# Summing the eight factor ranks by accumulating transfers issued by GpSimd

## The edit

The factors lie in memory by column block, half of the rows, and rank. SyncE loads rank 0 of each of the four parts (two column blocks, two halves) into slots 0 and 1 of `stage`, by a plain transfer of 0.5 MB. GpSimd then issues, for ranks 1 to 7, a transfer of 0.5 MB per part that adds into the same bytes; each waits for the one before it on that part. The additions on GpSimd (`fours`), VectorE (`twos`) and TensorE (`ranks`) are gone. The issues of a rank (`gather`) stand in GpSimd's list between its quantising steps (`less`).

```diff
 POOL_ORDER = """
-    less.c0 less.c1 less.c3 less.c4 less.c5 fours.4 less.x3 fours.5 less.x4 fours.6 less.x5 fours.7
-    less.x6 fours.8 less.x7 fmax.0 fours.9 bias.0 fours.10 bias.1 fours.11 bias.2 fours.12 bias.3
-    fours.13 bias.4 fours.14 bias.5 fours.15 bias.6 fmax.1 bias.7
+    gather.1 less.c0 gather.2 less.c1 gather.3 less.c3 gather.4 less.c4 gather.5 less.c5 gather.6 less.x3
+    gather.7 less.x4 less.x5 less.x6 less.x7 fmax.0 bias.0 bias.1 bias.2 bias.3 fmax.1 bias.4 bias.5 bias.6
+    bias.7
 """
 TENSOR_ORDER = """
-    ranks.0 ranks.1 chunk.0 third.0 chunk.1 third.1 chunk.2 third.2 chunk.3 third.3 third.4 chunk.4
-    third.5 chunk.5 third.6 chunk.6 chunk.7 third.7 ranks.2 product.3 ranks.3 turn.0 product.4 turn.1
+    chunk.0 third.0 chunk.1 third.1 chunk.2 third.2 chunk.3 third.3 third.4 chunk.4
+    third.5 chunk.5 third.6 chunk.6 chunk.7 third.7 product.3 turn.0 product.4 turn.1
...
+            for cb in range(CB):
+
+                wait_used(len(REST) - ST + cb)
+                for h in range(HALVES):
+                    sp.dma_start(f_sum(cb, h), fac[cb, h, 0]).then_inc(f_first[cb][h], 16)
...
-            def add_ranks(f):
-
-                po.wait_ge(*f_arrival(f))
-                s = f_slot(f)[0]
-                po.tensor_tensor(s[:, 0:D], s[:, 0:D], s[:, D:2 * D], ALU.add).then_inc(f_pooled, 1)
+            def add_rank(r):
+
+                for cb in range(CB):
+                    for h in range(HALVES):
+                        po.wait_ge(f_first[cb][h], 16)
+                        if r >= 2:
+                            po.wait_ge(f_added[cb][h], 16 * (r - 1))
+                        po.dma_start(f_sum(cb, h), fac[cb, h, r], accum_op=ALU.add).then_inc(f_added[cb][h], 16)
...
                 k, n = PIECES[cb][p]
-                if (cb, p) == (0, 0):
-                    act.wait_ge(f_summed, PE_F)
-                else:
-                    act.wait_ge(f_done, cb * KT + k + n - PE_F)
+                for h in range(k // HK, (k + n - 1) // HK + 1):
+                    act.wait_ge(f_added[cb][h], 16 * (RANK - 1))
                 i = cb * NP + p
```

More of the change, by code:

```diff
@@ L35 @@
 BW = OWN // CB
-NF = CB * KT
 ST = 4
@@ L65 @@
 NP = len(PIECES[0])
-PE_F = PIECES[0][0][1]
+HALVES = 2
+HK = KT // HALVES
 SCALAR_ORDER = """
@@ L81 @@
     floor.c0 round.c0 floor.c1 round.c1 round.c2 floor.c3 less.c2 round.c3 round.c4 floor.c5 round.c5
[L82 to L86, removed]
+    floor.c7 round.c6 round.c7 less.c6 round.x3 less.c7 round.x4 add.0 round.x5 floor.x6
+    inverse.0 round.x6 add.1 round.x7 add.2 inverse.1 add.3 low.0 add.4 ftop.0
+    low.1 inverse.2 fscale.0 add.5 inverse.3 flow.00 flow.01 flow.02 low.2 inverse.4
+    result.00 add.6 low.3 add.7 inverse.5 result.01 low.4 inverse.6     result.02 result.03 low.5 inverse.7 ftop.1 result.04 low.6 fscale.1 result.05 flow.10 low.7
     flow.11 result.06 flow.12 result.07 result.10 result.11 result.12 result.13 result.14 result.15
@@ L102 @@
 FFN_SEQ = [tuple(int(d) for d in w.split('.')[1]) for w in TENSOR_ORDER.split() if w.startswith('second')]
-F_DVE = [int(w.split('.')[1]) for w in VECTOR_ORDER.split() if w.startswith('fours')]
 def run_order(order, steps):
@@ L183, in build @@
         st_in = [sem(f"st_in{s}") for s in range(RING)]
-        hl_in = [sem(f"hl_in{s}") for s in range(2)]
-        fo_in = [sem(f"fo_in{s}") for s in range(OWN_U)]
+        f_first = [[sem(f"f_first{cb}{h}") for h in range(HALVES)] for cb in range(CB)]
+        f_added = [[sem(f"f_added{cb}{h}") for h in range(HALVES)] for cb in range(CB)]
         sum_done, dev_done, max_done, cabs_done = (sem(n) for n in ("sum_done", "dev_done", "max_done", "cabs_done"))
@@ L201, in build @@
         ffn_done, res_done, out_done = sem("ffn_done"), sem("res_done"), sem("out_done")
-        f_summed, f_pooled, f_fours, f_half, f_done, f_abs = (
-            sem(n) for n in ("f_summed", "f_pooled", "f_fours", "f_half", "f_done", "f_abs"))
+        f_abs = sem("f_abs")
         ftop_ready, fmax_ready, fs_ready, fhi_done, flo_done = (
@@ L227, in c_tile, with f_sum @@
             return tile('c', c)
[L231 to L242, removed]
+        def f_sum(cb, h):
+            return stage[:, cb, h * HK * BW:(h + 1) * HK * BW]
         def f_sums(cb, p):
             k, n = PIECES[cb][p]
-            if (cb, p) == (0, 0):
[L248 to L252, removed]
+            return stage[:, cb, k * BW:(k + n) * BW].rearrange("p (k n) -> p k n", k=n)
         def product(t):
@@ L305, in _ @@
                     sp.dma_start(biasb[:, :], bias.partition_broadcast(P)).then_inc(bias_in, 16)
[L307 to L322, removed]
-                    else:
-                        sp.wait_ge(flo_done, 1 + sum(k <= before for k, _ in PIECES[0][1:]))
-                sp.dma_start(f_slot(f)[0], fac[f]).then_inc(f_arrival(f)[0], 16)
+            for cb in range(CB):
+                wait_used(len(REST) - ST + cb)
+                for h in range(HALVES):
+                    sp.dma_start(f_sum(cb, h), fac[cb, h, 0]).then_inc(f_first[cb][h], 16)
             for g in range(CB * TB):
@@ L387, in add_bias @@
                 po.tensor_tensor(xo[:, t, 0:OWN], xo[:, t, 0:OWN], biasb[:, :], ALU.add).then_inc(biased, 1)
-            run_order(POOL_ORDER, {'less': quantise, 'fours': add_ranks, 'fmax': factor_max, 'bias': add_bias})
+            run_order(POOL_ORDER, {'less': quantise, 'gather': add_rank, 'fmax': factor_max, 'bias': add_bias})
         def dev_out(s):
@@ L661, in low_n @@
                 dve.tensor_tensor(nT[:, t, 1, :], ps_t[:, :], nT[:, t, 0, :], ALU.subtract).then_inc(lo_done, 1)
[L663 to L678, removed]
             def factor_top(cb):
@@ L707, in result @@
                     .then_inc(res_done, 1)
-            run_order(VECTOR_ORDER, {'floor': floor_offset, 'round': round_y, 'less': subtract, 'fours': add_fours, 'twos': add_twos,
-                                     'ftop': factor_top, 'fscale': factor_scale, 'flow': low_factors, 'add': add_att,
+            run_order(VECTOR_ORDER, {'floor': floor_offset, 'round': round_y, 'less': subtract, 'ftop': factor_top, 'fscale': factor_scale, 'flow': low_factors, 'add': add_att,
                                      'inverse': ln_scale, 'low': low_n, 'result': result})
@@ L730, in attend @@
                                  wq[:, k, h * H:(h + 1) * H], start=(k == 0), stop=(k == KT - 1))
[L732 to L741, removed]
             def attend_chunk(k):
@@ L796, in ffn @@
                 last.then_inc(ffn_done, 1)
-            run_order(TENSOR_ORDER, {'ranks': sum_factors, 'chunk': attend_chunk, 'third': attend_third, 'product': attention,
+            run_order(TENSOR_ORDER, {'chunk': attend_chunk, 'third': attend_third, 'product': attention,
                                      'turn': transpose_n, 'second': ffn})
@@ L804 @@
     "c_own": [OWN_U, P, UNIT * D], "c_rest": [REST_U, P, UNIT * D],
-    "mask": [1, D], "fac": [NF, P, RANK * BW], "bias": [OWN],
+    "mask": [1, D], "fac": [CB, HALVES, RANK, P, HK * BW], "bias": [OWN],
 }
@@ L826 @@
         others = [o for o in range(BATCH) if o != b]
-        f = factors[:, order, own].reshape(RANK, KT, P, CB, BW).transpose(3, 1, 2, 0, 4)
+        f = factors[:, order, own].reshape(RANK, HALVES, HK, P, CB, BW).transpose(4, 1, 0, 3, 2, 5)
         in_maps.append({
@@ L834 @@
             "mask": np.ascontiguousarray(mask[b][:, order]),
-            "fac": np.ascontiguousarray(f).reshape(NF, P, RANK * BW),
+            "fac": np.ascontiguousarray(f).reshape(CB, HALVES, RANK, P, HK * BW),
             "bias": np.ascontiguousarray(bias[own]),
```

## The program it belongs to

```python
def _fp8_quant_dequant(x):
    scale = 448.0 / max(amax(|x|), EPS)           # one scale for the whole tensor
    return float8_e4m3(clip(x * scale)) / scale
x = x + einsum('bmk,bkn->bmn', qdq(layernorm(x)), qdq(ctx)) + mask   # attention part, 4 x 1024 x 1024
mixed = einsum('btd,rde->bte', layernorm(x), factors) / sqrt(8) + bias   # factors: 8 x 1024 x 1024
x = x + mixed
```

## Baseline

| | |
|---|---|
| time, median of 3 | 277.39 us (276.41 to 278.92) |
| profiled execution, span of the slowest core | 276.8 us (its time is the span; cores 270.5 to 276.8 us) |
| VectorE busy | 210.4 us, 76% |
| ScalarE busy | 141.5 us, 51% |
| TensorE busy | 121.8 us, 44% |
| GpSimd busy | 109.7 us, 40% |
| DMA | 53.34 MB, mean 193 GB/s |

### One profiled run, no edit

One profiled execution on the slowest core, in us unless ns is written; L12 is line 12 of the kernel. 1 busy time (PEld: TensorE's weight loads), 2 busy tenths in 40 slices (PEclk: granted clock), 3 DMA queues, 4 the chain that ended last, 5 costly groups with the idle time before them and its releaser, 6 DMA issues.

```text
span 276.8 us, 2208 instructions; the slowest of 8 cores (270.5 to 276.8 us)
## 1 busy us (share of the span) xinstructions
PE 121.8 (44%) x704; PEld 86.8 (31%) x704; DVE 210.4 (76%) x249; ACT 141.5 (51%) x219; POOL 109.7 (40%) x63
## 2 busy tenths in 40 slices
PE   0000234352000000860085296619960659698996
PEld 0000233232000000640021052415430548577885
DVE  0386589986997999464499999999949999865121
ACT  3989399898993220051467715156843055761000
POOL 1000957880000012000988687873059694201000
PEclk9999999999999999995559977968996588999999
DMA  7999999999999999991026444120000970110211
GB/s 238 290 327 244 356 352 331 286 323 352 356 323 326 350 342 347 347 347 39 0 60 245 152 152 152 36 116 0 4 0 14 328 283 21 38 40 19 78 38 57
DMA packets 9514, 53.34 MB, mean 193 GB/s; under 512 B 1056, under 2 KB 3104, under 8 KB 3360
## 3 DMA queue, kind: packets, MB, share of 16 engines
q1 hardware_dynamic: 9504, 53.22, 57.1%
HBM read 51.12 MB, written 2.10 MB: 192 GB/s over the span
## 4 chain that ended last, share of the span: by engine, by line
DVE 42%; DMA 16%; issue 15%; PE 12%; SPq 7%; ACT 3%; POOL 2%; POOLq 1%; ACTq 1%; DVEq 0%
DMA stage<-x_rest 12%; PE ps_f L794 11%; DVE cmx L525 8%; DVE ctxo L571 5%; DMA stage<-c_rest 4%; DVE stage L676 4%; DVE dscr L557 4%; DVE xnT L571 4%; DVE xo L644 3%; SPq L302 3%; SPq L296 3%; DVE sqm L530 2%; DVE stage L678 2%; DVE xnT L661 2%; DVE ctxo L565 2%
## 5 line engine op out<-in xcount | busy, mean ns | idle before, releaser
L719 PE MATMUL ps_t<-ident,nbuf 128*128 128x128 f32 x128 | 25.7, 368 | 63.3 <-POOL nbuf L354 28.9
L794 PE MATMUL ps_f<-f_hi,xnT 128*128 128x256 f16 x256 | 45.3, 280 | 15.8 <-DVE f_lo L698 11.6
L719 PEld LDWEIGHTS ps_t<-ident,nbuf 128*128 128x128 f32 x128 | 21.1, 193 | 67.4 <-issue 64.3
L729 PE MATMUL ps_att<-wq,xqT 128*128 128x512 bf16 x112 | 31.3, 434 | 20.4 <-POOL wq L276 18.1
L530 DVE TENSOR_REDUCE sqm<-ps_att 128x1 f32<-128x1024 f32 x22 | 26.3, 1216 | 14.9 <-ACT ps_att L414 14.9
L794 PE MATMUL ps_f<-f_lo,xnT 128*128 128x256 f16 x128 | 35.8, 280 | 0.0
L276 POOL TENSOR_TENSOR xqT<-dscr,xnT 128x1024 bf16<-128x1024 f32 x8 | 20.1, 2515 | 31.0 <-DVE xnT L571 19.3
L794 PEld LDWEIGHTS ps_f<-f_hi,xnT 128*128 128x128 f16 x256 | 25.8, 101 | 20.5 <-issue 15.3
L739 PE MATMUL ps_f<-f_hi,ident 128*128 128x256 f32 x16 | 6.6, 602 | 45.1 <-DMA f_hi<-fac 45.1
L729 PEld LDWEIGHTS ps_att<-wq,xqT 128*128 128x128 bf16 x112 | 11.9, 109 | 38.2 <-POOL wq L276 19.9
L440 ACT ACTIVATE dscr<-ctxo,sc 128x1024 f32<-128x1024 f32 x6 | 6.8, 1140 | 31.1 <-DVE sc L551 22.0
(11 more groups left out here) (115 smaller groups left out, 337.7 us busy)
## 6 DMA issues: line engine op xcount, KB each, us to landing
stage<-x_rest SPq DMA_DIRECT2D x8, 1024.0 KB, 25.6
stage<-c_rest SPq DMA_DIRECT2D x8, 1024.0 KB, 13.3
stage<-fac SPq DMA_DIRECT2D x8, 1024.0 KB, 10.9
ctxo<-fac SPq DMA_DIRECT2D x6, 1024.0 KB, 5.4
xo<-x_own SPq DMA_DIRECT2D x4, 1024.0 KB, 10.8
ctxo<-c_own SPq DMA_DIRECT2D x4, 1024.0 KB, 28.9
xqT<-x_rest SPq DMA_DIRECT2D x4, 1024.0 KB, 23.8
xqT<-c_rest SPq DMA_DIRECT2D x4, 1024.0 KB, 14.0
```

Source lines behind the costliest of these rows:

```text
L719: last = pe.transpose(dst[:, k * P:(k + 1) * P], src[:, k * P:(k + 1) * P], ident[:, :])
L729: return pe.matmul(product(t)[0][:, h * H:(h + 1) * H], xqT[:, t, k * P:(k + 1) * P], wq[:, k, h * H:(h + 1) * H], start=(k == 0), stop=(k ...
L794: last = pe.matmul(dst, nT[:, t, s, k * P:(k + 1) * P], ff[:, cb, k, :], start=(k == 0 and i == 0), stop=(k == KT - 1 and i == len(parts) ...
```

## Measured

The edit cost 2.9% of the run time.

| | before | after |
|---|---|---|
| time, median of 4 (range) | 277.1 us (276.41 to 278.92) | 285.8 us (283.36 to 285.99) |
| ratio of the times | | 1.029, 95% interval 1.024 to 1.034 |
| profiled execution, span of the slowest core | 276.8 us | 284.1 us |
| VectorE busy | 210.4 us | 176.4 us |
| GpSimd busy | 109.7 us | 97.3 us |

A forecast was written before the change was run, and what follows sets the result against it. VectorE was taken to bound 160 to 250 us, TensorE the last 44. Sums at 201 us, first block near 221, sixteenth ending at 264, store near 267 gave 266 us, 80% range 249 to 290.

The forecast's parts named there:

- VectorE paces 160 to 250 us: VectorE is busy nearly all of that time; pairwise additions of the factors are 6% of the span, some 17 us.
- the attention rows, held until about 196 us, follow just in time: Attention rows, held by the last transfer rounds, are freed at once about 196 us by a less loaded VectorE.
- The adding transfers take 65 us for 14.7 MB, from 136 to 201 us: GpSimd's 28 adding transfers: 42 us at 352 GB/s, 84 us at half that rate, 65 us taken; factors summed at 201 us.
- 20.7 us from the maximum to the first block: Distance from the factor maximum to the second product's first block, kept from before; first block starts near 221 us.
- The sixteen blocks need 42.3 us: Second product on TensorE: 24 matmuls per block take about 2.65 us; the sixteenth block ends at 264 us.
- The other side: Additions in flight at half rate or below, sums at 220 us or later, kernel 286 us; over 1% slower: chance 0.35.

## Review

### Why the prediction was wrong

The kernel took 285.8 us, 2.9% more than before (277.1 us), where 266 us were predicted, with a range of 249 to 290 us. The main cause: after the change the attention part waits in the engines' fixed lists behind the adding transfers, which the DMA engines carry out at 211 GB/s. GpSimd's quantising steps stand between the seven rounds of about 10 us, and so the last attention product ends at 225.0 us instead of 205.2, and the second product starts at 225.0 instead of 216.8. With the quantising moved from GpSimd to VectorE and the attention's steps put ahead of the factors' on ScalarE and VectorE, the transfers untouched, it started at 210.6 us and the ratio to the kernel before fell from 1.029 to 0.993. The second cause: GpSimd's second maximum over partitions was put ahead of three bias additions, and VectorE waited 8.6 us for the first of them in the middle of the second product. With these additions back ahead of the maximum, and nothing else changed, the ratio fell from 1.029 to 0.999. With both the kernel took 265.4 us, 0.961 of the time before. That the transfers are slow because they add has a run of its own: with plain transfers in the same places, which leave the sum out, they ran at 272 GB/s and the second product started at 213.1 us. Each loss by itself is about as large as the whole slowdown; the late start cost 8.3 us, and the wait ate up what freed engines would have won in the last stage (56.5 us after the change with it, 48.2 without it, 57.5 before the change).

Point by point:

- **VectorE paces 160 to 250 us, and relieving it pays; the attention rows, held until about 196 us, follow just in time.** Half right. It was busy 81.86 of these 90 us before the change; from 140 to 180 us it was busy 39.79 of the 40 us before, and 11.52 after. But the relief went into idle time, as VectorE's next steps waited for ScalarE and that for GpSimd's held steps (35.0 us of waits). That the quantising steps would wait between the rounds was foreseen; that this would be harmless, since the attention rows would follow just in time, was not argued from any row, and it failed: the last attention product ended at 225.0 us.
- **The adding transfers take 65 us for 14.7 MB, from 136 to 201 us.** The mechanism was right and the size off. (The row of rates for the kernel before shows up to 356 GB/s and not 352, which changes little.) The first was issued at 132.0 us, the last at 197.6, and by the median of 9.4 us from issue to landing it landed at about 207: 75 us, not 65, and 207 us, not 201. The start needs only the first of the two column blocks, and its last sum was taken up at 202.05 us, so this error cost the start about 1 us. The rate was 211 GB/s, 0.60 of the 354 GB/s that plain loads reached. With the adding left out and all else kept, the same transfers ran at 272 GB/s and the kernel took 273.1 us, 0.979 of the kernel before. The Trainium skill (Collectives: The Full Stack, "The bandwidth ceiling: the fold count and why AG ≠ RS ≠ AR") says of collectives that a reducing transfer needs two source reads where a copy has one, and that a reduce-scatter came out at half the rate of an all-gather for that. Carried over to these transfers, that would be about half the rate, as an estimate; the trace agrees in direction, with 0.60 of the peak of plain loads and 0.78 of the plain transfers under the same waits.
- **20.7 us from the maximum to the first block, so a start at 221 us.** It started at 225.0, 4 us later, and by another way. The step took the old distance for a constant, and let the maximum follow the last sum at once. The old distance had additions of the factors in it, which the change takes out, as the chain of the kernel before shows (start us, us, what):

```profile
196.24 0.38 POOL sc L382
...
203.55 2.35 POOL ctxo L368
205.92 1.75 DVE ctxo L676
...
211.82 2.76 DVE stage L676
```

  After the change VectorE took the maximum at 211.18 us, and the first block came 13.9 us behind it and not 20.7. What was late was the maximum. ScalarE takes the absolute values of the sums in three pieces; it took the second at 202.05 us, when the last sum of the column block landed, and the third, which was ready too, only at 210.36, behind steps of two attention rows. One of these had waited 4.98 us for VectorE. So the maximum came 9.1 us behind the last sum. ScalarE's and VectorE's timelines (start us, us, engine, line, operation, [idle before <- releaser]):

```profile
202.05 0.63 ACT L451 ACTIVATE f_hi<-stage 128x512 f16<-128x512 f32 x1 [0.41 <-DMA stage<-fac]
...
210.36 0.61 ACT L451 ACTIVATE f_hi<-stage 128x512 f16<-128x512 f32 x1
...
211.18 0.14 DVE L635 TENSOR_REDUCE sc<-fl 128x1 f32<-128x3 f32 x1
```

  With the attention out of the way, 8.4 us lay between this second piece and the first matmul, against 23.0 after the change.
- **The sixteen blocks need 42.3 us, so the end is at 264.** This is the step with the largest error, 14 us of the 20. It took the time of the matmuls for the time of the stage. Nor were the last 44 us of the kernel before TensorE's alone: its unbroken run of matmuls there began at 249.91 us, 24.3 us before the last result. Before the change the stage already took 57.5 us from first block to last result, with the waits for the second maximum and its scale in it, and after the change it took 56.5. The maximum moved ahead of three bias additions was in the diff, and the prediction put no price on it. No later run came to 42.3 either; the shortest, with the bias first, took 48.2.
- **The other side: adding at half rate or below, sums at 220 us, 286 us.** The time was met and the way was only partly, so the hit is luck in part. The sums were there at 207 us. That the quantising waits behind them came true, and with it the attention was late; the wait behind the second maximum was not in it.

### What to carry to other kernels

Before waits on a slow transfer are put into an engine's list, look at what stands behind them in that list, and then at the lists of the engines that feed on it: here the hold on GpSimd was lifted and came back as 31.5 us of standing still on ScalarE, and, with the adding transfers kept, only with both lifted did the start move by more than 4 us. Work taken off an engine pays only where that engine ends the last wait of the stage; ask of every stage how long it takes from its first to its last instruction, and do not put the sum of its matmuls in its place. When a list is written anew, every step that changes its place beside the intended change wants a price of its own: a maximum over partitions put ahead of three small additions cost 3% here.

### What the runs showed of the hardware

- Transfers that add into SBUF ran at 211 GB/s on each of the eight cores with a DMA share of 1.06 to 1.07, whoever else was busy: 211 with VectorE busy 11.52 us of 40, and 211 with VectorE busy 34.93 us of 40, in the run with the quantising on VectorE and the attention's steps first. Over all runs with adding transfers the cores had 205 to 211. GpSimd mostly spent 0.86 us on the issue of one, and 0.53 us on a plain one of the same size.
- Four element-wise instructions of GpSimd in a row kept a small instruction of VectorE waiting for all four. GpSimd's and VectorE's timelines of the kernel after, with a tiny instruction (128x1) that takes 0.16 us elsewhere:

```profile
198.13 9.57 POOL L259 TENSOR_TENSOR xqT<-dscr,xnT 128x1024 bf16<-128x1024 f32 x4
...
197.70 10.02 DVE L626 SCALAR_TENSOR_TENSOR ln<-ln 128x1 f32<-128x1 f32 x1
207.65 1.27 DVE L614 SCALAR_TENSOR_TENSOR xo<-ps_att,sc,xo 128x1024 f32<-128x1024 f32 x1
```

  The Trainium skill (SBUF — State Buffer, "Who interferes with whom") says that a VectorE instruction with two SBUF inputs contends with a GpSimd instruction that reads SBUF, and that in a contest for the shared ports the other "fully blocks" for the whole instruction. The trace agrees that it blocks, and here the wait lasted through four instructions; on the other cores an instruction of this kind took 9.05 to 10.0 us there. It is not so in every such row: a little later three instructions of VectorE, which took 2.82 us in another run with GpSimd mostly idle, went between four additions of GpSimd and took 4.66 us.

```profile
219.45 4.66 DVE L651 SCALAR_TENSOR_TENSOR f_lo<-stage,sc,f_hi 128x1024 f16<-128x1024 f32 x3
...
220.60 5.85 POOL L359 TENSOR_TENSOR xo<-xo,biasb 128x512 f32<-128x512 f32 x4 [6.73 <-issue]
```

  What decides between the two no run shows. With the four steps moved to VectorE the long stall was gone and the ratio was 1.0175 instead of 1.029; that run also moved work, so the stall's own worth is not separated.
- GpSimd took about 6 us to go over to a maximum over partitions, and about 7 to come back: after the change the maximum at 213.50 us came 5.80 us after the step ahead of it, with its input ready since 211.3, and the bias addition behind it 6.73 us later; before the change the second one had 5.93 us ahead of it and 7.58 behind. The Trainium skill (GPSIMD Engine Reference, "Instruction dispatch") says that the first call to a freshly loaded routine additionally pays a load of about 6 us, with no visible instruction; the trace agrees in size on the way there, and no run here shows that a load is what fills the gaps. When the maximum's own input came late (241.5 us), the way there had already been covered and it started 0.3 us after its input, and only the way back was paid.
